# First transposes and the first half-swap of k moved to TensorE, loads put in another sequence

**Profiler page.** One profiled execution on the slowest core, in us unless ns is written; L12 is line 12 of the kernel. 1 busy time (PEld: TensorE's weight loads), 2 busy tenths in 40 slices (PEclk: granted clock), 3 DMA queues, 4 the chain that ended last, 5 costly groups with the idle time before them and its releaser, 6 DMA issues.

```text
span 888.2 us, 16817 instructions; the slowest of 8 cores (881.3 to 888.2 us)
## 1 busy us (share of the span) xinstructions
PE 823.0 (93%) x5256; PEld 441.4 (50%) x5256; DVE 406.7 (46%) x720; ACT 606.4 (68%) x1284; POOL 137.1 (15%) x108
## 2 busy tenths in 40 slices
PE   0549998999999999999999999999999999998996
PEld 0324533555464646455464646455464646453565
DVE  2222332546464553545464553545464553434354
ACT  0327577777777777777777777777777777779601
POOL 0010012030201212020301212120301212121230
PEclk9868797999999999999999999999999999999998
DMA  9699103023222303123232303123232302102112
GB/s 147 131 215 156 73 19 107 13 72 108 72 107 61 120 8 118 56 72 107 73 107 72 108 13 119 49 74 105 73 107 72 108 14 86 33 19 78 49 48 95
DMA packets 48995, 72.52 MB, mean 82 GB/s; under 512 B 36240, under 2 KB 37520, under 8 KB 44304
## 3 DMA queue, kind: packets, MB, share of 16 engines
q1 hardware_dynamic: 46864, 64.28, 23.7%
q0 software_dynamic: 2048, 7.17, 5.0%
HBM read 49.26 MB, written 16.78 MB: 74 GB/s over the span
## 4 chain that ended last, share of the span: by engine, by line
PE 89%; DMA 3%; ACT 3%; issue 2%; DVE 1%; SPq 0%; DVEq 0%; ACTq 0%
PE ps_x L459 15%; PE ps_o L494 14%; PE ps_m L474 13%; PE ps_m L593 12%; PE ps_o L496 12%; PE ps_m L546 7%; PE ps_m L562 6%; PE ps_m L528 4%; DMA s_h1T<-s_h1tok 3%; ACT s_E L1120 2%; PE ps_m L508 2%; PE ps_m L598 1%; PE ps_m L511 1%; DMA s_xtok<-xn 1%; PE ps_m L620 0%
## 5 line engine op out<-in xcount | busy, mean ns | idle before, releaser
L1120 ACT ACTIVATE s_E<-ps_x 128x1024 bf16<-128x1024 f32 x512 | 521.1, 1022 | 198.7 <-PE ps_x L461 198.4
L494 PE MATMUL ps_o<-s_E,s_vs 128*128 128x512 bf16 x512 | 195.4, 382 | 1.2 <-DVE s_vs L799 1.1
L496 PE MATMUL ps_o<-s_E,s_vs 128*128 128x512 bf16 x512 | 194.0, 379 | 0.0
L474 PE MATMUL ps_m<-s_wv,s_h1T 128*128 128x512 bf16 x512 | 123.2, 384 | 0.1
L593 PE MATMUL ps_m<-s_h,s_wwt 128*128 128x256 bf16 x960 | 121.6, 273 | 0.0
L459 PE MATMUL ps_x<-s_qn,s_kn 64*128 64x512 bf16 x256 | 100.6, 393 | 9.0 <-ACT s_E L1120 8.1
L459 PE MATMUL ps_x<-s_qn,s_ks 64*128 64x512 bf16 x256 | 98.2, 383 | 9.1 <-ACT s_E L1120 9.0
L424 POOL TENSOR_TENSOR s_xsq<-s_x 128x1024 bf16<-128x1024 f32 x16 | 30.3, 1892 | 494.1 <-DVE s_x L888 494.1
L593 PEld LDWEIGHTS ps_m<-s_h,s_wwt 128*128 128x128 bf16 x960 | 90.4, 98 | 25.6 <-issue 12.6
L546 PE MATMUL ps_m<-s_h1T,s_wk 128*128 128x256 bf16 x512 | 68.1, 292 | 36.9 <-DMA s_h1T<-s_h1tok 36.9
L1120 ACT ACTIVATION_READ_ACCUMULATOR s_E<-ps_x 128x1 f32 x512 | 102.3, 200 | 0.0
(11 more groups left out here) (112 smaller groups left out, 817.5 us busy)
## 6 DMA issues: line engine op xcount, KB each, us to landing
s_xtok<-xn SPq DMA_DIRECT2D x32, 512.0 KB, 4.5
s_x<-xt SPq DMA_DIRECT2D x16, 1024.0 KB, 5.0
y<-s_x SPq DMA_DIRECT2D x15, 1024.0 KB, 4.1
s_ks<-s_kn SPq DMA_DIRECT2D x32, 128.0 KB, 2.6
s_wv<-wv POOLq DMA_DIRECT2D x1, 2048.0 KB, 15.4
s_wwt<-wwt POOLq DMA_DIRECT2D x1, 2048.0 KB, 25.4
s_wk<-wk POOLq DMA_DIRECT2D x1, 1024.0 KB, 13.5
s_wq<-wq POOLq DMA_DIRECT2D x1, 1024.0 KB, 20.4
```

The lines of the kernel that those rows point to most:

```text
L474: mm = e.matmul(out[:], h1T[b % 2][:, d, tt * 128:(tt + 1) * 128], wv[:, d * 1024 + s * 512:d * 1024 + (s + 1) * 512], start=(d == 0), sto ...
L494: e.matmul(ps_o[:, 0:512], w, et[:, 0:512], start=(i % 16 == 0), stop=(i % 16 == 15))
L496: e.matmul(ps_o[:, 512:1024], w, et[:, 512:1024], start=(i % 16 == 0), stop=(i % 16 == 15)).then_inc(p_o, 1)
L1120: e.activation(etile(g), ps_x[g % 2][:], AF.Exp, bias=0.0, scale=SCALE, accum_out=spart[b % 2][:, i:i + 1]).then_inc(a_e, 1)
```

**Timings so far.**

| what | value |
| --- | --- |
| time, median of 3 runs (range) | 889.08 us (887.66 to 889.55) |
| the profiled execution: its own time, span of its slowest core | 889.74 us, 888.2 us |
| spans of the 8 cores | 881.3 to 888.2 us |
| TensorE matmul busy, of the span | 823.0 us (93%) |
| ScalarE busy | 606.4 us (68%) |
| VectorE busy | 406.7 us (46%) |
| share of the chain of waits that is TensorE, is DMA | 89%, 3% |
| TensorE idle before the keys' matmuls, put down to the DMA from h1tok to h1T | 36.9 us |
| tokens of block 1 issued | 22.57 us |
| start of the first scores of slot 0, of slot 1 | 35.41 us, 100.35 us |
| granted TensorE clock at 20 to 35 us, 35 to 40 us, 40 to 55 us | 1.00, 0.71, 0.50 |

**Task.**

```python
x = x + attn(layernorm(x), Mq, Mk, Mv)
x = x + ffn(layernorm(x), W, Wp, bp, sim, temp, Wd0, Wu0, ...)

# attn: H = 8, K = 64
q = (x @ Mq).reshape(B, H, C, K)
k = (x @ Mk).reshape(B, H, C, K)
v = (x @ Mv).reshape(B, H, C, -1)
scores = jnp.einsum('bhik,bhjk->bhij', q, k) * SCALE
w = jax.nn.softmax(scores, axis=2)
out = jnp.einsum('bhij,bhjv->bhiv', w, v)

# ffn: a dense product, and one of four low-rank experts for each token
base = jnp.einsum('bcd,od->bco', x, W)
proj = l2norm(xf @ Wp.T + bp, axis=1)
simn = l2norm(sim, axis=0)
logits = proj @ simn * jnp.exp(jnp.minimum(temp, CLAMP_MAX))
lw = softmax(logits, axis=1)          # the largest alone is kept
```

**Change tried.** The tokens of blocks 0 and 1 are transposed by 8 matmuls against the identity for each half block, into PSUM, and copied from there to `h1T` (one copy by ScalarE, three by VectorE). The first swap of k is two matmuls against the identity with its columns rolled by 64, and one copy. The identity is fetched first; wk, wq and wv follow without a wait; wpd, wwt and wup now wait for the swap of block 1. The inputs of the preparation are fetched in another sequence, its first matmuls stand ahead of slot 0, and the remaining ones are spread over the slot's second half; they use `ps_o` in place of the rotating banks. One Ln is issued ahead of the first norm.

```diff
     w["bcol"] = bcol.reshape(128, 256)
     w["tempw"] = np.ascontiguousarray(
         np.broadcast_to(inp["L0_ffn_temp"].reshape(1, 1), (128, 1)))
-    w["identc"] = np.eye(128, dtype=np.float32)
+    eye = np.eye(128, dtype=np.float32)
+    w["identc"] = np.concatenate([eye, np.roll(eye, 64, axis=1)], axis=1)
...
                 return src[:, (ot % 2) * 512:(ot % 2) * 512 + 512]
             g = use[NBLK + 1, "G"][0]
             return ps_m[1 - g] if ot == 6 else ps_m[g]
+        def wait_transposed(e, b):
+            if b >= 2:
+                e.wait_ge(h_tr[b % 2], 32 * (b // 2))
+            else:
+                e.wait_ge(c_h[0], b + 1)
+                e.wait_ge(c_h[1], b + 1)
+        def wait_swapped(e, b):
+            if b == 0:
+                e.wait_ge(d_ks, 1)
+            else:
+                e.wait_ge(k_sw[b % 2], 32 * ((b + 1) // 2))
...
             def transpose_h1(b):
                 if not is_block(b):
                     return
-                if b >= 2:
-                    e.wait_ge(p_v, 4 * (b - 1))
+                e.wait_ge(p_v, 4 * (b - 1))
                 for tt in range(2):
                     e.wait_ge(d_h1, 2 * b + tt + 1)
...
-                e.dma_start(bcol, dr["bcol"].ap()).then_inc(W["bcol"], 16)
-                e.dma_start(brow32, dr["brow"].ap()).then_inc(W["brow"], 16)
-                e.dma_start(wpn[:], dr["wpn"].ap()).then_inc(W["wpn"], 16)
             load_tokens(0)
-            transpose_h1(0)
+            e.dma_start(simx, dr["simx"].ap()).then_inc(W["simx"], 16)
+            e.dma_start(tmpt[:, 0:1], dr["tempw"].ap()).then_inc(W["tempw"], 16)
             load_tokens(1)
-            swap_k(-1)
-            transpose_h1(1)
+            e.dma_start(cst[:], dr["cst"].ap()).then_inc(W["cst"], 16)
+            e.dma_start(bcol, dr["bcol"].ap()).then_inc(W["bcol"], 16)
+            e.dma_start(brow32, dr["brow"].ap()).then_inc(W["brow"], 16)
             load_tokens(2)
-            load_prep()
+            e.dma_start(wpn[:], dr["wpn"].ap()).then_inc(W["wpn"], 16)
             swap_k(0)
             transpose_h1(2)
             load_tokens(3)
         def gpsimd_prog(e):
+            e.dma_start(identp[:], dr["identc"].ap()).then_inc(W["identc"], 16)
             e.dma_start(wk[:], dr["wk"].ap()).then_inc(W["wk"], 16)
             e.dma_start(wq[:], dr["wq"].ap()).then_inc(W["wq"], 16)
-            e.wait_ge(k_sw[0], 32)
             e.dma_start(wv[:], dr["wv"].ap()).then_inc(W["wv"], 16)
-            e.wait_ge(h_tr[1], 32)
+            e.dma_start(rows2[:], dr["rows2"].ap()).then_inc(W["rows2"], 16)
+            wait_swapped(e, 1)
             e.dma_start(wpd[:, :, 0:271],
                         dr["wpd"].ap().rearrange("p (a b) -> p a b", b=271)
                         ).then_inc(W["wpd"], 16)
-            e.dma_start(rows2[:], dr["rows2"].ap()).then_inc(W["rows2"], 16)
-            e.dma_start(identb[:], dr["identc"].ap()).then_inc(W["identc"], 16)
             e.dma_start(wwt[:], dr["wwt"].ap()).then_inc(W["wwt"], 16)
             e.dma_start(wup[:], dr["wup"].ap()).then_inc(W["wup"], 16)
...
                                   start=False, stop=True)
                 mm.then_inc(p_f, 1)
+            def transpose_first(b, tt, out):
+                e.wait_ge(d_h1, 2 * b + tt + 1)
+                for d in range(DT):
+                    mm = e.matmul(out[:, d * 128:(d + 1) * 128],
+                                  h1tok[tt][:, d * 128:(d + 1) * 128], identb,
+                                  start=True, stop=True)
+                mm.then_inc(p_t, 1)
+            def swap_first(u):
+                read_out(e, -1, f"K{u}")
+                mm = e.matmul(ps_x[0][:, u * 512:(u + 1) * 512], swapb,
+                              kn[0][:, u * 512:(u + 1) * 512], start=True, stop=True)
+                mm.then_inc(p_ks, 1)
             def prep_norm():
                 e.wait_ge(d_pp, 1)
-                free_bank(e, 0, "R1")
-                out = bank(0, "R1")
-                e.matmul(out[:, 0:15], ones32[:], ssq[:, 0:15], start=True, stop=False)
-                e.matmul(out[:, 0:15], ones32[:], ssq[:, 15:30], start=False, stop=True
+                e.matmul(ps_o[:, 0:15], ones32[:], ssq[:, 0:15], start=True, stop=False)
+                e.matmul(ps_o[:, 0:15], ones32[:], ssq[:, 15:30], start=False, stop=True
                          ).then_inc(p_pp, 1)
-            def prep_logits():
-                e.wait_ge(W["wpn"], 16)
-                e.wait_ge(W["bcol"], 16)
-                e.wait_ge(d_pp, 4)
-                free_bank(e, 0, "R2")
-                out = bank(0, "R2")
-                for d in range(DT):
+            def prep_logits(first, count):
+                if first == 0:
+                    e.wait_ge(W["wpn"], 16)
+                    e.wait_ge(d_pp, 4)
+                    e.wait_ge(c_h[0], 2)
+                    e.wait_ge(c_h[1], 2)
+                for d in range(first, first + count):
                     for p in range(2):
                         c0 = p * D + d * 128
-                        e.matmul(out[:, d * 15:(d + 1) * 15], wpn[:, c0:c0 + 128],
+                        e.matmul(ps_o[:, d * 15:(d + 1) * 15], wpn[:, c0:c0 + 128],
                                  simn[:, p * 15:(p + 1) * 15],
                                  start=(p == 0), stop=(p == 1))
-                e.matmul(out[:, 120:135], bcol[:, 0:128], simn[:, 0:15],
+            def prep_bias():
+                e.wait_ge(W["bcol"], 16)
+                e.matmul(ps_o[:, 120:135], bcol[:, 0:128], simn[:, 0:15],
                          start=True, stop=False)
-                e.matmul(out[:, 120:135], bcol[:, 128:256], simn[:, 15:30],
+                e.matmul(ps_o[:, 120:135], bcol[:, 128:256], simn[:, 15:30],
                          start=False, stop=True).then_inc(p_pp, 1)
...
                 ffn(t, 3)
             e.wait_ge(d_c, 4)
+            e.wait_ge(W["identc"], 16)
+            transpose_first(0, 0, ps_x[0])
+            transpose_first(0, 1, ps_x[1])
             keys(-1, 0)
             keys(-1, 1)
             queries(-1, 0)
+            swap_first(0)
+            swap_first(1)
+            prep_norm()
             queries(-1, 1)
             scores(0, 0)
+            e.wait_ge(a_pp, 1)
+            transpose_first(1, 0, ps_o)
             scores(0, 1)
+            e.wait_ge(c_h[0], 2)
+            transpose_first(1, 1, ps_o)
             scores(0, 2)
             keys(0, 0)
             scores(0, 3)
             scores(0, 5)
             queries(0, 1)
             scores(0, 6)
+            scores(0, 7)
             values(0, 0, 0, "U")
-            scores(0, 7)
+            scores(0, 8)
             values(0, 1, 0, "U")
-            scores(0, 8)
+            scores(0, 9)
             values(0, 2, 0, "U")
-            prep_norm()
-            scores(0, 9)
+            scores(0, 10)
             values(0, 3, 0, "U")
-            scores(0, 10)
+            scores(0, 11)
+            prep_logits(0, 2)
             values(0, 0)
-            scores(0, 11)
+            scores(0, 12)
+            prep_logits(2, 2)
             values(0, 1)
-            scores(0, 12)
+            scores(0, 13)
+            prep_logits(4, 2)
             values(0, 2)
-            scores(0, 13)
-            prep_logits()
             scores(0, 14)
+            prep_logits(6, 2)
             values(0, 3)
             scores(0, 15)
+            prep_bias()
             for t in range(1, NBLK):
...
                 if tt == 0:
                     e.wait_ge(a_r1, b + 1)
                     e.wait_ge(d_bn, 2 * (b + 1))
-                    if b:
-                        wait_parity(e, h_tr, b - 1, 32)
+                    if b >= 3:
+                        wait_transposed(e, b - 1)
+                    elif b:
+                        e.wait_ge(p_t, 2 * b)
                 e.tensor_scalar(h1tok[tt][:], xtok[tt][:], mv[:, 2 * tt:2 * tt + 1],
...
                 add_ffn(t, 2)
                 add_ffn(t, 3)
+            def copy_transposed(b, tt, src):
+                e.wait_ge(p_t, 2 * b + tt + 1)
+                e.tensor_copy(h1T[b][:, :, tt * 128:(tt + 1) * 128],
+                              src.rearrange("p (a b) -> p a b", b=128)
+                              ).then_inc(c_h[tt], 1)
             first_stats(0)
             first_apply(0, 0)
             first_apply(0, 1)
+            copy_transposed(0, 1, ps_x[1])
+            prep_start()
             keys(-1, 0)
             keys(-1, 1)
+            e.wait_ge(p_ks, 2)
+            e.tensor_copy(ks[0][:], ps_x[0][:]).then_inc(d_ks, 1)
             first_stats(1)
             first_apply(1, 0)
             first_apply(1, 1)
+            copy_transposed(1, 0, ps_o)
+            copy_transposed(1, 1, ps_o)
+            prep_scale()
             keys(0, 0)
             keys(0, 1)
             first_stats(2)
             first_apply(2, 0)
             first_apply(2, 1)
-            values(0, 0, 0, "U")
```

(93 more changed lines are left out.)

**Estimate beforehand.** TensorE, busy 93% of the span, was taken to set the end, so start-up time saved comes off it: second keys 17 us earlier, 889.1 minus 17 gives 872 us, between 866 and 879; faster 0.95.

**Effect.** The edit saved 0.98% of the run time.

The changed kernel takes 880.68 us (median of 4 runs, 879.37 to 881.18), the kernel before 889.32 us: a ratio of 0.9902, 95% interval 0.9886 to 0.9918. It is 8.6 us faster, half of the 17 us that were forecast, and above the range of 866 to 879.

A forecast was written before the change was run, and what follows sets the result against it.

The forecast's parts named there:

- Block 1's tokens land within about 10 us, before VectorE needs them: Start-up: block 1's tokens, asked for near 13.5 us, take 5.0 us undisturbed or about twice that, landing before VectorE finishes block 0's keys.
- The strongest way to the other side: the value weights starve these tokens: Start-up: 2 MB of unwaited value weights starve block 1's tokens and queries' weights; second keys near 55 us, 891 us; slower 0.03.
- Seven microseconds come from block 0: Block 0: keys start near 17.5 us and take 6.32, first scores start near 28 instead of 35.4, some 7 us.
- Three microseconds for matmuls and copies of a block: Blocks 0 and 1: 16 small matmuls and two copies replace each DMA transpose, estimated at 3 us for a block.
- The second keys, those of block 1, start near 36 in place of 52.94: Block 1: statistics, scale, transposes and copies end near 35, so second keys start near 36 instead of 52.94 us, 17 us.
- Behind the second keys TensorE's work costs the same: From the second keys on: TensorE does the same work in order, almost without a gap; the router's preparation costs the same.
- The value weights come in time: Slot 0's values: their weights still come before they are used, near 50 us.

**Why the prediction was wrong.**

The direction was right and the size was not: 8.6 us in place of 17. The measured outcome is the sum of three parts, taken off one after another on the chip. TensorE's transposes of the first two blocks gain 11.5 us: with the value weights held back the kernel takes 872.3 us, and 883.8 with the DMA transposes put back as well. The rest of the change, mainly slot 0's new order, gains 5.5 us more (883.8 against 889.3). And fetching the value weights without a wait takes 8.4 us back (880.7 against 872.3). The main cause of the small gain is this last one: it delays block 1's tokens, which landed 26.2 us after their request.

- *Block 1's tokens land within about 10 us, before VectorE needs them.* This is the step that failed. The last of them landed 26.2 us after the request, and TensorE stood idle 11.6 us for them. The forecast took 5.0 us, the median of six loads (block 1's own, 4.6 us, fell into a gap of the weights' queue), and doubled it. But from 11 to 28 us the weights' queue held 87.7% of the engines' time, and the tokens' queue moved 0.67 MB. With the value weights held it moved 1.34 MB, the two halves of the tokens landed 11.8 to 13.7 us after issue (medians on the eight cores; 20.0 to 24.3 without), VectorE found them there when it was done with the swapped k, and the kernel took 872.3 us. The Trainium skill, "DMA: Bandwidth & Descriptors", section "Queues, rings and completion order", says that each DMA engine takes turns between the queues that have work, a packet at a time. The trace agrees, as the profile counts packets: in that stretch both queues had nearly as many (286 and 278), those of the weights 9 KB on average and the others 2.4.
- *The strongest way to the other side: the value weights starve these tokens.* For the tokens the mechanism was named and was right. It was priced at 891 us in all and held unlikely; it happened, and cost 8.4 us. The queries' weights, which it named as well, landed as before (20.9 us after issue, 20.4 before). A queue that the diff lets run without a wait should have been set against what lands beside it.
- *Seven microseconds come from block 0.* The first scores started at 29.2 us, near the forecast 28, partly by luck: the keys started at 16.9 us, near the forecast 17.5, but only after TensorE had waited 4.0 us for their weights, which the sum left out, and they took 5.3 us, not 6.3. The forecast put these 6.3 us to a cold TensorE; the profile's granted clock reads 1.00 there in both kernels, so these rows don't show it. By itself the earlier start brought nothing: in ScalarE's list the norm of block 1 stands ahead of the first exponential, so that this ran at 40.1 us, against 35.9 in the kernel before. Whatever block 0 gained waited for block 1.
- *Three microseconds for matmuls and copies of a block.* Right for block 0, 3.2 us (10.98 to 14.2) with the two copies nearly side by side on ScalarE and VectorE. For block 1 it was 5.2 us from the first matmul to the keys (41.40 to 46.59): VectorE makes both copies, 1.24 us each, and the second half's matmuls wait for the first copy.
- *The second keys, those of block 1, start near 36 in place of 52.94.* 52.94 was that of the slowest core alone; in the changed kernel they started at 46.59 on the slowest. The copy behind their first half lies at 52.4 to 56.6 us on the eight cores before, 49.0 to 50.3 after, and 40.1 to 41.5 with the value weights held.
- *Behind the second keys TensorE's work costs the same.* Wrong in the kernel's favour: the stretch to slot 1 fell from 44.2 to 37.6 us. Before, ScalarE waited 3.7 us for block 2's statistics in the middle of the exponentials, TensorE 2.9 us for ScalarE, and at the lower clock its next queries took 3.60 us for 1.92. Two of the eight cores kept the higher clock after an equal wait, and there the whole stretch was 40.3 us. The change moves that norm 8 exponentials later; putting it back where it was, with the value weights held, made 872.3 into 880.8 us. Spreading the router's matmuls gave at most 1 or 2 us, which the times do not resolve. So the kernel with the value weights held meets the forecast 872 us partly by accident: its second keys came 14 us earlier (median of the cores, 54.5 to 40.6), not 17, and slot 0 was 7 us shorter, not unchanged. Nor does all that is gained at the start come off the end: slot 1 began 19.6 us earlier there (97.1 to 77.4), the time fell by 17.0.
- *The value weights come in time.* Right: with or without the wait no value matmul waited for them, so that fetching them early bought nothing.

**What to carry to other kernels.**

A load that is let loose early can be paid for by whatever else is landing then, as block 1's tokens paid here: before a wait on a weight fetch is dropped, look at what is needed first and what shares the DMA engines with it, and price the small load by the rows in which the big one runs, not by its median over quiet stretches. When a wait on the path is taken away, follow every engine's list up to the next wait; here the gain of block 0 stopped at block 1's tokens, and a norm placed 8 exponentials too early in ScalarE's list cost 8 us with the value weights held. Read the point that a gain is counted from on all cores, not on the slowest alone.

**What the runs showed of the hardware.**

Moving two loads of 15 KB and 0.5 KB out of the tokens' queue made them land 3 and 8 us sooner, but did not move the tokens, which shared the engines with 2 MB of weights: here the order within a queue mattered less than what stood in the other.

In the kernel before, TensorE waited 2.8 to 2.9 us for the exponentials in the middle of slot 0 on every core. On two cores the granted clock was still 1.00 behind this wait (66 to 70 us) and the next 16 query matmuls took 1.92 us; on five it fell to 0.50 and they took 3.60 us, on one 2.77. An equal wait had more than one price, so it should be read on several cores.

Near the end some of the gain was lost again. From the last exponential to the end the eight cores took 49.2 to 50.7 us before and 49.2 to 52.6 after. The load of the last residual block, 1 MB, took 4.6 to 5.9 us before and 4.9 to 7.6 after, and VectorE waited up to 4.1 us for it, up to 2.0 before. The cores start slot 1 closer together after the change (84.8 to 88.3 us, 94.5 to 101.1 before), but with the value weights held and the DMA transposes put back they are as close (92.2 to 95.9) and the load takes 4.9 to 6.1 us, so this does not explain it; the cause stays open.
